# The convolution's edge correction: from a product on TensorE to an addition on GpSimd

## The chip, the cores and the metric

One core of one Trainium2 chip. The metric is the device time of one execution in microseconds; three runs of the kernel before gave 594.38, 594.84 and 595.09, so the median is 594.84 us.

The engines are called as the profile calls them: PE is TensorE, DVE is VectorE, ACT is ScalarE, POOL is GpSimd, SP is SyncE. Each runs its own queue of instructions in order, and they wait for each other by semaphores.

## The reference

For x of 16 sequences of 256 tokens by 128 features (float32) the reference computes

```python
x = x + layernorm(block(layernorm(x)))      # a selective state space block
x = x + layernorm(ffn(layernorm(x)))        # a linear layer on fp8-rounded operands
```

The part of the block that matters here is its front:

```python
xz = x @ W_in + b_in                        # 128 -> 512
x_in, z = split(xz, 2)                      # 256 and 256
xt = conv_general_dilated(x_in^T, conv_w, padding=[(3, 0)], groups=256) + conv_b   # 4 taps, causal
x_conv = silu(xt)
```

x_conv then gives B, C and delta, a scan over time with 16 states for each of the 256 channels follows, and y * silu(z) goes through W_out, a residual and a layer normalization. The bias b_in is not zero, and the convolution pads x_in (with its bias) with three zeros.

## The kernel before

**Tiling.** The 16 sequences are worked off as 8 pairs (PAIRS = 8, TOK = 512 tokens each). A pair's 256 channels lie in two halves of 128 partitions. After a prologue for pair 0 the kernel runs one slot for each pair (`slot(pr, ...)` on each engine). A slot has 16 units: a unit is one group of two states of one of the two sequences. For each unit PE makes the drive in PSUM (`drive_unit`, L1075 by a diagonal matrix from POOL, or L1072 by transposing what POOL has scaled), DVE scans it (L1297), PE transposes the states two units later (`transpose_states`, L1092), and ACT (L828) or DVE (L1320) weighs them with C; POOL's accumulating DMAs (L582) add the terms.

**Front and back in the same slot.** Between the units of slot p stand the front of pair p+1 (convolution, silu, delta, u) and the back of pair p-1 (sum of states, gate, projection, normalizations). Their places are written out by hand in four tables, POOL_STEPS, ACT_STEPS, PE_STEPS and DVE_STEPS (L86 to L94): numbers count places in a slot, two for each unit on POOL and DVE, three for each unit on ACT and PE. So `front_in=(1, 5, 20, 22)` on PE puts the convolution of half 0 into unit 0, that of half 1 into unit 1, and the two products for z into units 6 and 7.

**The convolution.** It is folded into the projection: w_tap holds W_in times each tap, and four products (L1018), each over the transposed tokens shifted by one, accumulate in one PSUM bank. A float32 product of 512 columns is two passes on PE. The bias then is one column for all tokens (in_bias = b_in times the sum of the taps, plus conv_b), which is wrong for the first three tokens of each sequence, where some taps see padding. The tile edge, 128 partitions by half by sequence by 3, holds minus the surplus. It is made once on POOL in the prologue (L664) and added in PSUM by a fifth product with the identity over 6 columns (L1023); this product signals front_full.

**Behind it.** ACT copies the bank with the bias to pre (L750, `front_xin`, places 5 and 9, the tile dt_v), signals xin_ready twice a pair, and at place 21 (unit 7) applies silu to both halves (L758, `front_silu_x`) to give xc. The same bank, fbank, serves all front and back products of a slot in turn; PE takes it again for half 1 when xin_ready shows half 0 read. Pair 0's front is in the prologue: there ACT applies silu straight from PSUM (L894).

**POOL around the change.** In a slot POOL works, at each unit n, first on the diagonal or the scaling for unit n+3 (`diag_b`, L566, or `scale_u`, L551; units 2, 6, 8, 10, 12 and 15 are scaled), then on the steps of place 2n, then on the DMA of terms of unit n-4, then on the steps of place 2n+1. The steps of the back that matter here: sum_states (L591, L593) at place 5 releases PE's transposes for back_y (L1102); back_gate (L598) at place 9 releases the output projection (L1110); back_root (L618) is at place 15.

Slot p is counted below from the pair that it scans; its front work is for pair p+1, so fronts stand in slots 0 to 6.

Of the kernel before, what the change touches and what calls it, by code (L numbers as in the profile page):

```python
# [34 lines left out]
ALU = mybir.AluOpType  # L35
# [3 lines left out]
P = 128  # L39
# [4 lines left out]
TAPS = 4  # L44
L = 256
BATCH = 16
PAIR = 2
# [35 lines left out]

POOL_STEPS = dict(front_root=(2,), front_residual=(31,), front_u=(25,), back_gate=(9,), back_affine=(18,),  # L86
                  back_sum=(25,), sum_states=(5,), back_root=(15, 22, 25))
ACT_STEPS = dict(back_h2T=(47,), front_xin=(5, 9), silu_table=(21,), front_silu=(21, 22, 23), exp_table=(23,),
                 front_norm=(12,), front_xnT=(23,), front_dt=(29, 30), front_exp=(34,), front_log=(34,),
# [7 lines left out]
def due(steps, name, at):  # L97

    return [k for k, place in enumerate(steps[name]) if place == at]
# [48 lines left out]
def nth(pair, per, k):  # L148

    return pair.v * per + k  # L150
# [21 lines left out]
def build_sandwich(nc, x, W_in, b_in, conv_w, conv_b, W_xp, b_xp, W_dt, b_dt, A_log, D_skip,  # L172
                   W_out, b_out, alpha, beta, ffn_w, ffn_b, out):
    ctx = ExitStack()
    with ctx:
# [6 lines left out]
        def sem(name):  # L182
            return ctx.enter_context(nc.semaphore(name))
# [14 lines left out]
        w_tap = sb("w_tap", [P, TAPS, DI])  # L198
# [3 lines left out]
        edge = sb("edge", [P, HALVES, PAIR, TAPS - 1])  # L202
# [11 lines left out]
        ident = sb("ident", [P, P])  # L214
# [12 lines left out]
        xnT = sb("xnT", [DM, PAIR, TAPS - 1 + L])  # L227
# [102 lines left out]
        taps_ready = sem("taps_ready")  # L330
        edge_step = sem("edge_step")
        edge_ready = sem("edge_ready")
        xc_ready = sem("xc_ready")
        sz_ready = sem("sz_ready")
        dt_ready = sem("dt_ready")
# [79 lines left out]
        def is_first(pr):  # L415
            return isinstance(pr.v, int) and pr.v == 0
# [4 lines left out]
        def front_bank(pr, k):  # L421

            if is_first(pr):
                return first_banks[k]
            return fbank[:, :]
# [79 lines left out]
        def _(pool):  # L505
# [11 lines left out]
            def front_root(pr):  # L517

                pool.wait_ge(ln1_var, nth(pr, 1, 1))
                if pr.after(1):  # L520

                    pool.wait_ge(xn_ready, nth(pr, 1, 0))
                nc.gpsimd.tensor_tensor(rstd1[:, :], var1[:, :], minus_half[:, :], ALU.pow).then_inc(ln1_rstd, 1)  # L523

            def front_residual(pr, par):
# [4 lines left out]
                if not pr.after(1):  # L530
                    pool.wait_ge(wr_loaded, 16 * 6)
                nc.gpsimd.tensor_tensor(chunks(xnb[:, par, :]), chunks(xn[:, par, :]), on_chunks(bout_r[:, :]), ALU.add)\
                    .then_inc(xnb_ready, 1)

            def front_u(pr, par):

                pool.wait_ge(delta_ready, nth(pr, 1, 1))
                d = delta[:, par, :, :, :].rearrange("p h b t -> p h (b t)")
                nc.gpsimd.tensor_tensor(u[:, :, :], d, xc[:, par, :, :], ALU.mult).then_inc(u_ready, 1)  # L539
# [81 lines left out]
            def steps_at(pr, par, at, front, back):  # L621

                nxt, npar, prv, ppar = pr.plus(1), 1 - par, pr.plus(-1), 1 - par
                if front:
                    for _ in due(POOL_STEPS, "front_root", at):
                        front_root(pr.plus(2))
                    for _ in due(POOL_STEPS, "front_residual", at):
                        front_residual(nxt, npar)
                    for _ in due(POOL_STEPS, "front_u", at):
                        front_u(nxt, npar)  # L630
                if back:
                    for _ in due(POOL_STEPS, "sum_states", at):
                        sum_states(prv, ppar)
                    for _ in due(POOL_STEPS, "back_gate", at):
                        back_gate(prv, ppar)
                    for _ in due(POOL_STEPS, "back_affine", at):
                        back_affine(prv)
                    for _ in due(POOL_STEPS, "back_sum", at):
                        back_sum(prv)
                    for k in due(POOL_STEPS, "back_root", at):  # L640
                        back_root(prv, k)
# [67 lines left out]
        def _(act):  # L709
# [41 lines left out]
                    .then_inc(xin_ready, 1)  # L751

            def front_silu_x(pr, par):
                act.wait_ge(xin_ready, nth(pr, 2, 2))
                if pr.after(2):

                    act.wait_ge(y_ready, nth(pr.plus(-2), 2, 2))
                nc.scalar.activation(xc[:, par, :, :], pre[:, :, :], ACT.Silu)\  # L758
                    .then_inc(xc_ready, 1)
# [217 lines left out]
        def _(pe):  # L977
# [32 lines left out]
            def front_in(pr, k, slot_of=None):  # L1010

                if k == 0:
                    pe.wait_ge(xnT_ready, nth(pr, 1, 1))
                bank_free(slot_of, "front_in", k)
                if k < HALVES:

                    for tap in range(TAPS):
                        nc.tensor.matmul(front_bank(pr, k), w_tap[:, tap, P * k:P * k + P],  # L1018
                                         xnT[:, :, tap:tap + L], start=(tap == 0), stop=False)
                    if k == 0 and is_first(pr):  # L1020
                        pe.wait_ge(edge_ready, TAPS + 1)
                    taken = front_bank(pr, k).rearrange("p (b t) -> p b t", b=PAIR)
                    nc.tensor.matmul(taken[:, :, 0:TAPS - 1], ident[:, :], edge[:, k, :, :], start=False, stop=True)                        .then_inc(front_full, 1)  # L1023
                else:
                    nc.tensor.matmul(front_bank(pr, k), w_in[:, P * k:P * k + P], xnT[:, :, TAPS - 1:],
                                     start=True, stop=True).then_inc(front_full, 1)
# [663 lines left out]
```

## Time and profile before

| what | value |
|---|---|
| median of 3 runs | 594.84 us (594.38 to 595.09) |
| profiled execution, its own time | 592.99 us |
| its span, first to last instruction | 591.2 us |
| PE busy | 509.0 us, 86% |
| DVE busy | 503.8 us, 85% |
| ACT busy | 435.8 us, 74% |
| POOL busy | 352.3 us, 60% |
| L1018, tap products | 112 passes, 50.4 us busy |
| L1297, scans | 256, 297.6 us busy |

Busy time of PE is modelled: passes are pipelined and a recorded pass overlaps its neighbours, so for PE the distance between starts says more than a duration. Idle time is shown in brackets behind an instruction with the one that ended it. PE's clock is granted at one of two levels and is shown as 1.00 or 0.50 (PEclk).

### The profile page before, as it was taken

The numbers are of one execution on the slowest core, as the hardware profiler recorded it, in microseconds if no ns is written. First come the engines' busy times: TensorE is split into PE (matmuls) and PEld (weight loads), VectorE is DVE, ScalarE is ACT, GpSimd is POOL, SyncE is SP. The second block draws the span as 40 slices with busy tenths as digits, with TensorE's granted clock in tenths as the row PEclk, the third lists the DMA queues.
The fourth block names the chain that finished last, engine by engine and source line by source line (L and its number), as shares of the span: only waits on it lengthen the run. The fifth ranks groups of instructions, "written<-read, shape, count | busy, mean of one in ns | idle before, by whom it ended". The sixth has DMA issues, their size and how long they took to land.

```text
span 591.2 us, 9040 instructions
## 1 busy us (share of the span) xinstructions
PE 509.0 (86%) x2879; PEld 395.6 (67%) x2879; DVE 503.8 (85%) x1023; ACT 435.8 (74%) x875; POOL 352.3 (60%) x329
## 2 busy tenths in 40 slices
PE   6999899996999989998999899988999879765292
PEld 4567687875696867776687769676777668654130
DVE  5358799989998989899898899898989999987795
ACT  3569994999489957998499949995799948730274
POOL 3055464948485866857494858586685859620154
PEclk8999999999899889998999899998999899978555
DMA  7203451234505350515123350535051614460028
GB/s 200 50 1 66 78 108 37 50 59 84 95 1 108 72 108 1 106 37 107 37 41 68 76 103 1 106 73 108 0 108 37 117 27 89 77 121 0 1 43 189
DMA packets 19918, 41.21 MB, mean 70 GB/s; under 512 B 3744, under 2 KB 10016, under 8 KB 19872
## 3 DMA queue, kind: packets, MB, share of 16 engines
q0 software_dynamic: 9936, 34.87, 31.3%
q1 hardware_dynamic: 9936, 5.78, 3.8%
q8 instruction: 23, 0.38, 0.2%
q14 instruction: 23, 0.19, 0.1%
HBM read 3.68 MB, written 2.10 MB: 10 GB/s over the span
## 4 chain that ended last, share of the span: by engine, by line
PE 52%; DVE 21%; ACT 12%; POOL 8%; issue 5%; DMA 0%; DVEq 0%; POOLq 0%; ACTq 0%
PE drive L1075 15%; PE hT L1092 10%; DVE state L1297 8%; PE fbank L1018 8%; PE fbank L1033 4%; PE drive L1072 3%; DVE acc_d L1320 3%; POOL u L539 3%; ACT term L828 2%; PE fbank L1110 2%; ACT nrm L718 2%; ACT L771 2%; POOL state L687 2%; PE fbank L1102 1%; DVE delta L1286 1%
## 5 line engine op out<-in xcount | busy, mean ns | idle before, releaser
L1297 DVE TENSOR_TENSOR_SCAN state<-decay,drive 128x512 f32<-128x512 f32 x256 | 297.6, 1204 | 25.8 <-ACT decay L807 12.6
L807 ACT ACTIVATE decay<-delta,a_neg 128x510 f32<-128x510 f32 x256 | 171.4, 730 | 26.1 <-DVE state L1297 24.2
L1092 PE MATMUL hT<-ident,state 128*128 128x128 f32 x1024 | 148.7, 282 | 21.8 <-DVE acc_d L1320 13.8
L1075 PE MATMUL drive<-diag,uT 128*128 128x256 f32 x640 | 163.6, 402 | 1.1 <-DVE uT L1497 0.8
L1092 PEld LDWEIGHTS hT<-ident,state 128*128 128x128 f32 x1024 | 122.6, 145 | 49.0 <-ACT term L828 15.8
L1075 PEld LDWEIGHTS drive<-diag,uT 128*128 128x128 f32 x640 | 124.3, 204 | 20.8 <-issue 3.9
L828 ACT ACTIVATE term<-hT,Ct 128x256 f32<-128x256 f32 x256 | 102.6, 484 | 2.6 <-PE hT L1092 2.6
L551 POOL TENSOR_TENSOR scaled<-uT,Bt 128x1024 f32<-128x1024 f32 x48 | 95.5, 1990 | 6.1 <-DVE uT L1497 4.2
L566 POOL TENSOR_SCALAR_AFFINE_SELECT diag<-Bt 128x512 f32<-128x512 f32 x80 | 59.1, 791 | 28.3 <-DVE Ct L1279 13.5
L582 POOL DMA_DIRECT2D acc<-term x64 | 61.6, 967 | 16.6 <-issue 8.7
L1320 DVE SCALAR_TENSOR_TENSOR acc_d<-hT,Ct,acc_d 128x256 f32<-128x256 f32 x160 | 66.6, 471 | 5.1 <-PE hT L1092 5.1
L1018 PE MATMUL fbank<-xnT,w_tap 128*128 128x512 f32 x112 | 50.4, 591 | 0.0
L1072 PE MATMUL drive<-ident,scaled 128*128 128x128 f32 x384 | 50.0, 273 | 0.0
L1072 PEld LDWEIGHTS drive<-ident,scaled 128*128 128x128 f32 x384 | 43.7, 142 | 0.0
L603 POOL TENSOR_TENSOR nrm<-nrm,alpha_r 128x512 f32<-128x512 f32 x7 | 8.9, 1273 | 50.6 <-ACT nrm L718 50.6
L750 ACT ACTIVATE dt_v<-fbank,in_bias 128x512 f32<-128x512 f32 x14 | 9.6, 687 | 37.5 <-PE fbank L1023 37.5
L687 POOL TENSOR_TENSOR state<-state 128x512 f32<-128x512 f32 x8 | 10.1, 1259 | 40.3 <-DVE state L1603 40.3
L1018 PEld LDWEIGHTS fbank<-xnT,w_tap 128*128 128x128 f32 x112 | 20.2, 189 | 20.4 <-issue 20.2
L523 POOL TENSOR_TENSOR rstd<-var,minus_half 128x4 f32<-128x4 f32 x9 | 9.3, 1032 | 39.5 <-DVE var L1258 39.4
L1033 PE MATMUL fbank<-xc,w_dt 128*128 128x512 f32 x56 | 26.9, 602 | 4.4 <-ACT xnT L712 4.4
L828 ACT ACTIVATE acc<-hT,Ct 128x256 f32<-128x256 f32 x64 | 25.0, 478 | 6.9 <-PE hT L1092 6.9
L591 POOL TENSOR_TENSOR acc<-acc 128x512 f32<-128x512 f32 x14 | 17.8, 1274 | 17.8 <-DVE acc_d L1320 17.8
(191 smaller groups left out, 664.2 us busy)
## 6 DMA issues: line engine op xcount, KB each, us to landing
acc<-term POOLq DMA_DIRECT2D x64, 512.0 KB, 4.7
out_dram<-x_all SPq DMA_DIRECT2D x7, 256.0 KB, 3.1
x_all<-term POOLq DMA_DIRECT2D x5, 256.0 KB, 3.9
x_all<-in_L_attn_x_dram SPq DMA_DIRECT2D x2, 256.0 KB, 3.5
state<-in_L_attn_conv_w_dram SPq DMA_DIRECT2D x1, 512.0 KB, 5.1
w_in<-in_L_attn_W_in_dram SPq DMA_DIRECT2D x1, 256.0 KB, 4.1
w_dt<-in_L_attn_W_dt_dram SPq DMA_DIRECT2D x1, 256.0 KB, 4.0
out_dram<-x_all SPq DMA_DIRECT2D x2, 128.0 KB, 2.9
```

The costliest lines, as they stand in the source:

```text
L551: nc.gpsimd.tensor_tensor(scaled[:, j % 2, :, :, :], u_t, b_t, ALU.mult).then_inc(diag_ready, 1)
L566: nc.gpsimd.affine_select(out=diag[:, n % DIAGS, :, :, :].rearrange("p c s t -> p (c s) t"), in_=b_cols, compare_op=ALU.is_equal, fill=0.0 ...
L582: pool.dma_start(acc[:, par, b, :, :, :], term[:, j % TERMS, :, :, :], accum_op=ALU.add)\
L807: last = nc.scalar.activation(decay[:, g % DECAYS, h, :, s, 1:], delta[:, par, h, :, 1:], ACT.Exp, scale=a_neg[:, h, SG * g + s:SG * g + s ...
L828: last = nc.scalar.activation(into, hT[:, ring(n, c), DI * s:DI * s + DI], ACT.Copy, scale=Ct[:, par, TC * b + c, SG * g + s:SG * g + s + 1])
L1018: nc.tensor.matmul(front_bank(pr, k), w_tap[:, tap, P * k:P * k + P], xnT[:, :, tap:tap + L], start=(tap == 0), stop=False)
L1033: last = nc.tensor.matmul(front_bank(pr, 4 + m), w_dt[:, h, P * m:P * m + P], xc[:, par, h, :], start=(h == 0), stop=(h == HALVES - 1))
L1072: last = nc.tensor.transpose(dst[:, s, P * c:P * c + P], scaled[:, MUL_U.index(n) % 2, c, s, P * h:P * h + P], ident[:, :])
L1075: last = nc.tensor.matmul(dst[:, :, P * c:P * c + P], uT[:, par, TC * b + c, P * h:P * h + P], diag[:, n % DIAGS, c, :, :], start=True, st ...
L1092: last = nc.tensor.transpose(hT[:, ring(n, c), DI * s + P * h:DI * s + P * h + P], state[:, n % STATES, h, s, P * c:P * c + P], ident[:, :])
L1297: nc.vector.tensor_tensor_scan(state[:, n % STATES, h, :, :].rearrange("p s t -> p (s t)"), decay[:, g % DECAYS, h, b, :, :].rearrange("p ...
L1320: nc.vector.scalar_tensor_tensor(out=a, in0=src, scalar=by, in1=a, op0=ALU.mult, op1=ALU.add)\
```

## The change

For pairs 1 to 7 the product with the identity (L1023) is no longer issued; the last tap product closes the accumulation and signals front_full. POOL adds edge to the first three tokens of each sequence and half in pre, in SBUF, one instruction for both halves and both sequences. It does so at place 11 of the slot (the second place of unit 5), after it has waited for both of ACT's copies, and signals the new semaphore edge_added. ACT's silu waits for that in place of xin_ready. Pair 0 stays as it was.

```diff
 
 
 
-POOL_STEPS = dict(front_root=(2,), front_residual=(31,), front_u=(25,), back_gate=(9,), back_affine=(18,),
+POOL_STEPS = dict(front_edge=(11,), front_root=(2,), front_residual=(31,), front_u=(25,), back_gate=(9,), back_affine=(18,),
                   back_sum=(25,), sum_states=(5,), back_root=(15, 22, 25))
 ACT_STEPS = dict(back_h2T=(47,), front_xin=(5, 9), silu_table=(21,), front_silu=(21, 22, 23), exp_table=(23,),
                  front_norm=(12,), front_xnT=(23,), front_dt=(29, 30), front_exp=(34,), front_log=(34,),
@@ -330,6 +330,7 @@
         taps_ready = sem("taps_ready")
         edge_step = sem("edge_step")
         edge_ready = sem("edge_ready")
+        edge_added = sem("edge_added")
         xc_ready = sem("xc_ready")
         sz_ready = sem("sz_ready")
         dt_ready = sem("dt_ready")
@@ -532,6 +533,12 @@
                 nc.gpsimd.tensor_tensor(chunks(xnb[:, par, :]), chunks(xn[:, par, :]), on_chunks(bout_r[:, :]), ALU.add)\
                     .then_inc(xnb_ready, 1)
 
+            def front_edge(pr):
+
+                pool.wait_ge(xin_ready, nth(pr, 2, 2))
+                first = pre[:, :, :].rearrange("p h (b t) -> p h b t", b=PAIR)[:, :, :, 0:TAPS - 1]
+                nc.gpsimd.tensor_tensor(first, first, edge[:, :, :, :], ALU.add).then_inc(edge_added, 1)
+
             def front_u(pr, par):
 
                 pool.wait_ge(delta_ready, nth(pr, 1, 1))
@@ -624,6 +631,8 @@
                 if front:
                     for _ in due(POOL_STEPS, "front_root", at):
                         front_root(pr.plus(2))
+                    for _ in due(POOL_STEPS, "front_edge", at):
+                        front_edge(nxt)
                     for _ in due(POOL_STEPS, "front_residual", at):
                         front_residual(nxt, npar)
                     for _ in due(POOL_STEPS, "front_u", at):
@@ -751,7 +760,7 @@
                     .then_inc(xin_ready, 1)
 
             def front_silu_x(pr, par):
-                act.wait_ge(xin_ready, nth(pr, 2, 2))
+                act.wait_ge(edge_added, nth(pr, 1, 0))
                 if pr.after(2):
 
                     act.wait_ge(y_ready, nth(pr.plus(-2), 2, 2))
@@ -1015,12 +1024,14 @@
                 if k < HALVES:
 
                     for tap in range(TAPS):
-                        nc.tensor.matmul(front_bank(pr, k), w_tap[:, tap, P * k:P * k + P],
-                                         xnT[:, :, tap:tap + L], start=(tap == 0), stop=False)
+                        last = nc.tensor.matmul(front_bank(pr, k), w_tap[:, tap, P * k:P * k + P], xnT[:, :, tap:tap + L],
+                                                start=(tap == 0), stop=(tap == TAPS - 1 and not is_first(pr)))
                     if k == 0 and is_first(pr):
                         pe.wait_ge(edge_ready, TAPS + 1)
-                    taken = front_bank(pr, k).rearrange("p (b t) -> p b t", b=PAIR)
-                    nc.tensor.matmul(taken[:, :, 0:TAPS - 1], ident[:, :], edge[:, k, :, :], start=False, stop=True)                        .then_inc(front_full, 1)
+                    if is_first(pr):
+                        taken = front_bank(pr, k).rearrange("p (b t) -> p b t", b=PAIR)
+                        last = nc.tensor.matmul(taken[:, :, 0:TAPS - 1], ident[:, :], edge[:, k, :, :], start=False, stop=True)
+                    last.then_inc(front_full, 1)
                 else:
                     nc.tensor.matmul(front_bank(pr, k), w_in[:, P * k:P * k + P], xnT[:, :, TAPS - 1:],
                                      start=True, stop=True).then_inc(front_full, 1)
```

## Rows read from the trace of the kernel before

**Rows 1.** The page: busy time, share and instructions by engine; chain that ended last.

```profile
PE 509.0 (86%) x2879; PEld 395.6 (67%) x2879; DVE 503.8 (85%) x1023; ACT 435.8 (74%) x875; POOL 352.3 (60%) x329
...
PE 52%; DVE 21%; ACT 12%; POOL 8%; issue 5%; DMA 0%; DVEq 0%; POOLq 0%; ACTq 0%
```

**Rows 2.** L1023 alone: count, min/median/max ns, first and last start.

```profile
L1023 PE MATMUL fbank<-edge,ident x28: 168/212/254, 36.4 to 418.9; 128*128 128x6 f32 x28
```

**Rows 3.** Timeline of PE, slot 4: start, us, instruction [idle before].

```profile
281.74 3.60 PE L1018 MATMUL fbank<-xnT,w_tap 128*128 128x512 f32 x8
285.18 0.28 PE L1023 MATMUL fbank<-edge,ident 128*128 128x6 f32 x2
285.32 0.64 PE L1092 MATMUL hT<-ident,state 128*128 128x128 f32 x4
...
298.08 0.60 PE L1102 MATMUL fbank<-ident,acc 128*128 128x128 f32 x4
...
315.59 1.89 PE L1075 MATMUL drive<-diag,uT 128*128 128x256 f32 x8
```

**Rows 4.** Timeline of DVE, slot 4.

```profile
285.99 1.27 DVE L1320 SCALAR_TENSOR_TENSOR acc_d<-hT,Ct,acc_d 128x256 f32<-128x256 f32 x3 [1.26 <-PE hT L1092]
...
292.74 1.22 DVE L1297 TENSOR_TENSOR_SCAN state<-decay,drive 128x512 f32<-128x512 f32 x1 [0.18 <-PE drive L1072]
...
305.57 0.69 DVE L1357 TENSOR_TENSOR res<-fbank,xnb 128x512 f32<-128x512 f32 x1
```

**Rows 5.** Timeline of POOL, slot 4.

```profile
296.59 1.27 POOL L593 TENSOR_TENSOR acc<-acc,acc_d 128x512 f32<-128x512 f32 x1
...
303.38 1.90 POOL L551 TENSOR_TENSOR scaled<-uT,Bt 128x1024 f32<-128x1024 f32 x1
...
321.99 1.28 POOL L603 TENSOR_TENSOR nrm<-nrm,alpha_r 128x512 f32<-128x512 f32 x1 [7.95 <-ACT nrm L718]
```

**Rows 6.** Busy time in one stretch: length, PE, PEld, DVE, ACT, POOL, PEclk, DMA, GB/s.

```profile
342.90:361.40 18.50, 18.50 (x94) 13.38 (x94) 18.32 (x34) 10.59 (x22) 10.55 (x11) 1.00 0.27 52
```

**Rows 7.** Timeline of PE: front work of slots 5 and 6, back_y of slot 5.

```profile
344.44 1.02 PE L1018 MATMUL fbank<-xnT,w_tap 128*128 128x512 f32 x2
...
360.93 0.66 PE L1102 MATMUL fbank<-ident,acc 128*128 128x128 f32 x4
...
408.83 1.02 PE L1018 MATMUL fbank<-xnT,w_tap 128*128 128x512 f32 x2
```

**Rows 8.** Timeline of POOL, slot 5, last sum of states.

```profile
359.60 1.27 POOL L593 TENSOR_TENSOR acc<-acc,acc_d 128x512 f32<-128x512 f32 x1
```

**Rows 9.** Timeline of DVE, slots 0 and 1.

```profile
37.69 2.33 DVE L1297 TENSOR_TENSOR_SCAN state<-decay,drive 128x512 f32<-128x512 f32 x2 [1.46 <-PE drive L1075]
...
93.23 1.27 DVE L1320 SCALAR_TENSOR_TENSOR acc_d<-hT,Ct,acc_d 128x256 f32<-128x256 f32 x3 [0.17 <-PE hT L1092]
```

**Rows 10.** Groups of POOL's instructions: busy us, mean ns, idle before.

```profile
L591 POOL TENSOR_TENSOR acc<-acc 128x512 f32<-128x512 f32 x14 | 17.8, 1274 | 17.8 <-DVE acc_d L1320 17.8
L598 POOL TENSOR_TENSOR yv<-yv,sz 128x1024 f32<-128x1024 f32 x7 | 16.6, 2370 | 5.1 <-PE drive L1075 5.1
...
L523 POOL TENSOR_TENSOR rstd<-var,minus_half 128x4 f32<-128x4 f32 x9 | 9.3, 1032 | 39.5 <-DVE var L1258 39.4
...
L664 POOL TENSOR_TENSOR edge<-cw_upto,b_minus 128x4 f32<-128x4 f32 x3 | 0.5, 201 | 0.0
```

**Rows 11.** Timeline of ACT, slot 4.

```profile
292.15 0.69 ACT L750 ACTIVATE dt_v<-fbank,in_bias 128x512 f32<-128x512 f32 x1 [0.89 <-PE fbank L1023]
...
308.78 1.06 ACT L758 ACTIVATE xc<-dt_v 128x1024 f32<-128x1024 f32 x1
```

**Rows 12.** Timeline of POOL, slot 0.

```profile
51.17 0.63 POOL L566 TENSOR_SCALAR_AFFINE_SELECT diag<-Bt 128x512 f32<-128x512 f32 x1 [2.91 <-PE drive L1075]
```

**Rows 13.** Busy time in two stretches behind a slot's last gap.

```profile
342.00:344.00 2.00, 2.00 (x12) 1.75 (x11) 2.00 (x3) 1.83 (x4) 1.12 (x2) 1.00 1.04 197
405.00:407.00 2.00, 2.00 (x8) 1.73 (x7) 2.00 (x2) 1.83 (x4) 1.12 (x3) 0.50 0.97 184
```

**Rows 14.** Timeline of PE, the last projection.

```profile
539.31 2.05 PE L1222 MATMUL drive<-w_out,yv 128*128 128x128 f32 x16 [1.64 <-DVE yv L1520]
```

## The prediction

> **What bounds the kernel now.** I read the page's busy shares and its chain of waits first. PE is busy for 86% of the span, DVE for 85%, ACT for 74%, POOL for 60%, and the chain that ended last runs over PE for 52% and over POOL for 8% [rows 1]. With two engines near 85% neither bounds alone, and a sum of shares says nothing. What counts is who waits for whom, in each slot of 64 us, around the two products that the change takes away.
>
> The timeline of PE in slot 4 (front work from 281.74 us) shows eight tap passes for half 0, the edge product, transposes of states; then a drive unit, more transposes, and the same for half 1 [rows 3]. DVE's timeline shows idle time that PE ends: 1.26 us before the accumulation at 285.99 us, whose transposed states stand behind the first edge product on PE, and 0.18 us before the scan at 292.74 us, whose drive stands right behind the second [rows 4]. Here DVE follows PE.
>
> Slot 5 differs. Its front work starts 62.70 us after slot 4's (344.44 less 281.74), slot 6's 64.39 us after that (408.83) [rows 3, 7]. Between 342.9 and 361.4 us DVE is busy for 18.32 of 18.50 us, so it leads and PE follows [rows 6]. PE's first transpose of back_y starts at 360.93 us, 0.06 us after POOL's last sum has ended (359.60 + 1.27 = 360.87): it waited for the sum [rows 7, 8]. In slot 4 the same transpose starts at 298.08 us, 0.22 us after the sum's end at 296.59 + 1.27 = 297.86: there PE's own queue was the later one, by 0.16 us [rows 3, 5].
>
> **What is removed.** An edge product is two passes of 128x6; there are 28 passes for pairs 1 to 7, with 0.17 to 0.25 us recorded for each [rows 2]. Those durations overlap their neighbours, so they are not what a product costs. That is read from starts: the first pass begins at 285.18 us, 3.44 us after the eight tap passes began, and the transposes behind it at 285.32 us [rows 3]: 0.14 us (0.138 unrounded). Without the product the transposes can start where it started. So 14 products are 1.9 us of PE's queue, 0.28 us a slot.
>
> **How much of it reaches the end.** In slots 0 to 4 and 6 it passes on whole. In slot 4 the DVE starts 0.14 us earlier at 285.99 us and is then busy up to the accumulation that releases POOL, so POOL's four sums end 0.14 us earlier, and PE could begin back_y at 297.78 us (360.93 - 360.87 = 0.06 behind the sum). PE itself comes 0.28 us earlier, at 297.80 instead of 298.08. The two just meet and no wait appears [rows 3, 5]. At 292.74 us DVE comes 0.14 us sooner and its drive 0.28 us sooner, so 0.04 us of that wait is left [rows 4]. Slots 1, 2, 3 and 6 have the same waits; the smallest is 0.17 us at 93.23 us in slot 1, which still covers 0.14. In slot 0 DVE waits 1.46 us for the drive behind the first product [rows 9]. Slot 5 gains nothing: what PE saves before 360.9 us it spends waiting for POOL's sums, which follow a DVE that the change doesn't help. Sum: 6 slots x 0.277 = 1.66 us, off the profiled 592.99 us (span 591.2 us). I take it off the median of 594.84 us too, which lies 1.85 us above the profiled run: 593.2 us.
>
> **What is added.** POOL gets seven additions of 128x12, an access of 2x2x3 elements. The trace has none of that shape. The nearest is the edge's own product of 128x4 at 0.20 us, which is the lower bound; 128x512 of sum_states takes 1.27 us, which puts 2.1 ns on each further element, so 0.22 us on twelve. The upper bound is 1.03 us, for a power of 128x4 [rows 10]. I take 0.22 us, as an addition is nearest to the product; an instruction more on POOL can't be a gain. It stands behind the scaling for unit 8 and in front of the diagonal for unit 9, the DMA of terms, the scaling for unit 10 and back_root, all delayed by it. Its own wait, for xin_ready, has long been met: in slot 4 ACT's second copy ends at 292.15 + 0.69 us and POOL gets there at 303.38 + 1.90 = 305.28 us [rows 5, 11]. What queues behind it has cover: PE begins unit 9 only at 315.59 us, 10 us later, and POOL idles 7.95 us before 321.99 us, where its delay is made good [rows 3, 5]. In slot 0 POOL idles 2.91 us right behind the place [rows 12]. Both bounds fit under these covers, so the term is nothing; with the cover gone it would be 7 x 0.22 = 1.5 us, or 7.2 us at 1.03.
>
> **The new wait.** ACT's silu of xc waits for edge_added instead of xin_ready. Behind it on ACT stand terms, the second silu of z, a table load and the copy of xnT, for which PE waits. The silu starts at 308.78 us and the edge would be in by about 305.5 us: 3.3 us of cover [rows 5, 11]. But it now hangs on POOL's queue, whose gate follows DVE's y, so this is where a longer POOL would be felt. ACT's copies out of PSUM come 0.14 us sooner; nothing waits for them but the next bank, which PE takes much later. Pair 0 keeps its products.
>
> The Trainium skill speaks against the engine: "GPSIMD Engine Reference", section 4.1 Engine selection, sends elementwise work to VectorE, GpSimd being about half as fast with two inputs. The trace agrees on the rate: 128x512 takes 1.27 us on POOL and 0.69 us on DVE [rows 4, 10]. The rule would only matter for the sum if POOL's time were on the path, and its idle time says that it isn't.
>
> **TensorE's clock** is the largest unknown. At the end of each slot PE idles for some 2 us before back_transpose. In slots 1, 2, 3, 5 and 6 the work right behind was granted 0.50 (1.2 GHz), as at 405 to 407 us; at the end of slot 4, at 342 to 344 us, it was granted 1.00 (2.4 GHz) [rows 13]. That is why slot 4 took 62.70 us and slot 5 64.39: such a stretch is worth 1.69 us, as much as the change. The change moves each of these gaps by up to 1.66 us, and I can't say how each falls. I take no net flip for the forecast, and one either way for the range. The Trainium skill, "TensorE: Matmul & The Clock Gate", Part 1, says that the monitor isn't tied to the kernel and the number of cold matmuls changes from run to run. By that, flips come without the change as well, in the kernel before too.
>
> **Rivals.**
> (a) The forecast, 593.2 us.
> (b) One more gap stays without half clock behind it: 593.2 - 1.69 = 591.5 us. For it: five of six gaps have it now, so more can be gained than lost.
> (c) The saving is eaten: because the gap of slot 4 now gets half clock (+1.69 - 1.66), or because DVE leads in every slot as in slot 5. Time 594.8 us. For it: DVE is as busy as PE [rows 1], and the margin at back_y is only 0.02 us. Against it: DVE's waits in the other slots [rows 4, 9].
> (d) Slower, by the clock: the gap of slot 4 gets half clock (+1.69) and so does the last projection at 539.31 us, 16 passes in 2.05 us now on the path at full clock [rows 14], which would take up to twice that. Together 1.69 + 2.05 - 1.66 = +2.1 us: 596.9 us. It needs both; one alone is (c).
> (e) Slower, by POOL: the addition takes over 3.3 us and holds the silu. The gate's 128x1024, the longest of POOL, takes 2.4 us in the page's groups [rows 10], so a few elements shouldn't.
>
> **How the numbers follow.** Chances: (a) 0.50, (b) 0.15, (c) 0.28, (d) 0.05, (e) 0.02. The bound of what a measurement can tell from no change, 0.2%, is 1.19 us here, a time of 593.65 us. (a) lies 0.5 us inside it, so 0.03 of (a) goes to "same". Faster 0.62, same 0.31, slower 0.07. The range takes in (b) and (c), with 0.2 us more at each end for the spread of the runs shown: 591.3 to 595.0 us.
>
> **What would show it.** The profile after should have the edge's product for pair 0 alone; transposes 3.44 us after the start of the tap passes instead of 3.58; seven POOL additions of about 0.2 us; no idle time of ACT in front of the silu of xc; DVE's idle time 0.14 us shorter both at the accumulation and at the scan; and slots of 64.1 us where half clock follows the gap. I am wrong if slots with half clock keep 64.4 us, if ACT waits for POOL at the silu, or if the number of half-clock stretches changes.

## The result and the profile after

The changed kernel took 592.12 us (median of 5 runs, 591.55 to 593.76) against 594.84 us before (5 runs, 594.38 to 595.63). The ratio is 0.9962 with a 95% interval of 0.9944 to 0.9981: 2.3 us faster, by 1.1 to 3.3 us (2.7 us between the two medians). Three variants that keep the change and add something small (two powers on POOL, shift1 on POOL, an earlier copy; all below) gave 0.9943 to 0.9952 on other occasions, so the estimates of its worth run from 2.3 to 3.4 us. All times and ratios are of executions in the usual, fast state; only two of the variant that keeps the products and adds zeros (1348 and 740 us) fell outside it, one of them the profiled one, whose trace is therefore not used.

The profiled execution took 592.68 us with a span of 591.0 us, only 0.3 us less than the profiled one of before, which was itself 1.85 us under its kernel's median. Where the rest of the gain stayed in these two profiles is part of what follows.

The page of the changed kernel, busy shares and chain that ended last (for rows 1):

```profile
PE 504.5 (85%) x2851; PEld 390.3 (66%) x2851; DVE 504.4 (85%) x1023; ACT 436.3 (74%) x875; POOL 353.6 (60%) x336
...
PE 49%; DVE 23%; ACT 12%; POOL 8%; issue 6%; DMA 0%; DVEq 0%; POOLq 0%; ACTq 0%
```

The 28 passes are gone from PE, and POOL has seven instructions more. Lines have moved: L1018 is now L1027, L1092 is L1103, L1102 is L1113, L1119 is L1130, L1262 is L1273, L593 is L600, L758 is L767. The timeline of PE in slot 3 (for rows 3):

```profile
216.84 3.60 PE L1027 MATMUL fbank<-xnT,w_tap 128*128 128x512 f32 x8
220.28 0.60 PE L1103 MATMUL hT<-ident,state 128*128 128x128 f32 x4
220.71 1.89 PE L1086 MATMUL drive<-diag,uT 128*128 128x256 f32 x8
...
228.50 1.89 PE L1086 MATMUL drive<-diag,uT 128*128 128x256 f32 x8
...
231.10 1.89 PE L1086 MATMUL drive<-diag,uT 128*128 128x256 f32 x8
232.83 0.65 PE L1113 MATMUL fbank<-ident,acc 128*128 128x128 f32 x4
```

The transposes start 3.44 us after the taps, as worked out. But back_y starts 15.99 us after the front's start where it took 16.34 (298.08 - 281.74): 0.35 us less, not 0.28. The four transposes now take 220.71 - 220.28 = 0.43 us to the next instruction. Behind the product they took 285.79 - 285.32 = 0.47 us; this is the line that follows them in slot 4 of the kernel before:

```profile
285.79 1.89 PE L1075 MATMUL drive<-diag,uT 128*128 128x256 f32 x8
```

So a product costs 0.14 us itself and some 0.035 us in what follows, 0.35 us a slot for two.

DVE, POOL and ACT of the same slot (for rows 4, 5 and 11):

```profile
220.92 1.27 DVE L1331 SCALAR_TENSOR_TENSOR acc_d<-hT,Ct,acc_d 128x256 f32<-128x256 f32 x3 [1.09 <-PE hT L1103]
...
227.49 1.22 DVE L1308 TENSOR_TENSOR_SCAN state<-decay,drive 128x512 f32<-128x512 f32 x1
228.63 0.23 DVE L1273 SCALAR_TENSOR_TENSOR shift<-mv,rstd 128x4 f32<-128x4 f32 x1
```

```profile
231.50 1.27 POOL L600 TENSOR_TENSOR acc<-acc,acc_d 128x512 f32<-128x512 f32 x1
...
238.18 1.90 POOL L558 TENSOR_TENSOR scaled<-uT,Bt 128x1024 f32<-128x1024 f32 x1
240.03 0.21 POOL L540 TENSOR_TENSOR dt_v<-dt_v,edge 128x12 f32<-128x12 f32 x1
```

```profile
243.58 1.06 ACT L767 ACTIVATE xc<-dt_v 128x1024 f32<-128x1024 f32 x1
```

DVE's idle time at the accumulation fell by 0.17 us (1.26 to 1.09), and that at the scan is gone. POOL's last sum ends at 232.77 us and PE starts back_y 0.06 us later, as close behind as in slot 5 of before, where PE waited for the sum. But PE shows no idle time in front of it either: the eight passes ahead of it take 232.83 - 231.10 = 1.73 us, as the same group does at 228.50. The two meet, and the margin that PE's queue had over POOL's sums is used up. The addition is in by 240.24 us, 3.3 us before the silu, and ACT shows no idle time in front of it.

Behind the gaps at the ends of slots (for rows 13; busy time in stretches, PEclk third from the end):

```profile
149.00:151.00 2.00, 2.00 (x7) 1.73 (x6) 2.00 (x3) 1.83 (x4) 1.15 (x3) 0.50 1.03 195
214.00:216.00 2.00, 2.00 (x6) 1.57 (x5) 2.00 (x4) 1.32 (x2) 1.84 (x2) 0.50 0.96 178
277.00:279.00 2.00, 2.00 (x13) 1.75 (x11) 2.00 (x2) 1.83 (x4) 1.14 (x3) 1.00 0.99 188
340.00:342.00 2.00, 2.00 (x8) 1.64 (x7) 2.00 (x3) 1.83 (x4) 1.14 (x3) 0.50 1.03 197
405.00:407.00 2.00, 2.00 (x6) 1.49 (x5) 2.00 (x4) 1.33 (x2) 1.79 (x2) 0.50 0.94 174
468.00:470.00 2.00, 2.00 (x13) 1.75 (x11) 2.00 (x2) 1.83 (x4) 1.13 (x3) 1.00 0.98 186
480.00:482.00 2.00, 2.00 (x10) 1.91 (x9) 2.00 (x2) 1.19 (x4) 1.92 (x2) 0.50 0.00 0
```

Four of the six gaps are followed by 0.50, where five were before. The seventh row is a half-clock stretch at 480 us; in the profile before PE had full clock there.

Slot lengths from the starts of the tap products, in us (f: full clock behind the slot's last gap):

| kernel | slot 0 | 1 | 2 | 3 | 4 | 5 | sum | half clock behind the 6 gaps |
|---|---|---|---|---|---|---|---|---|
| before | 56.02 | 64.02 | 64.37 | 64.38 | 62.70 f | 64.39 | 375.86 | 5 |
| changed | 55.65 | 64.01 | 64.08 | 62.38 f | 64.56 | 64.09 | 374.76 | 4 |

Each slot can be cut at the end of its gap, where back_transpose starts. Here are slots 4 and 5 of before, then slots 4 and 5 of the changed kernel:

```profile
340.63 0.63 PE L1119 MATMUL fbank<-ident,h 128*128 128x128 f32 x4 [1.98 <-ACT uT L793]
403.51 0.63 PE L1119 MATMUL fbank<-ident,h 128*128 128x128 f32 x4 [1.97 <-ACT uT L793]
```

```profile
338.30 0.63 PE L1130 MATMUL fbank<-ident,h 128*128 128x128 f32 x4 [1.97 <-ACT uT L802]
402.38 0.63 PE L1130 MATMUL fbank<-ident,h 128*128 128x128 f32 x4 [1.97 <-ACT uT L802]
```

The same cut in all slots that have a gap, in us:

| stretch | slot 1 | 2 | 3 | 4 | 5 | 6 |
|---|---|---|---|---|---|---|
| before, front to back_transpose | 58.86 | 58.88 | 58.89 | 58.89 | 59.07 | 58.88 |
| changed, front to back_transpose | 58.57 | 58.59 | 58.57 | 59.07 | 58.60 | 58.56 |
| before, back_transpose to next front | 5.15 | 5.49 | 5.49 | 3.81 f | 5.32 | |
| changed, back_transpose to next front | 5.44 | 5.49 | 3.81 f | 5.49 | 5.49 | |

The first two rows are the change's own effect. A slot is 0.29 to 0.32 us shorter, except the one behind a gap with full clock: that is 59.07 us long with the products and without them. Together with the 0.37 us of slot 0, slots 0 to 6 are 1.9 us shorter up to the gap. The last two rows are the clock. A gap with full clock saves 1.68 us, and half clock does not always cost that much: in slot 1 of before it sets in 0.53 us after back_transpose, and the stretch takes 5.15 us; in the changed kernel it sets in 1.10 us after it, and the stretch takes 5.44. So slot 1's 0.29 us are lost behind its gap, and the whole slot looks unchanged (64.02 and 64.01).

The changed kernel's sixth gap has full clock too: its back_transpose starts at 466.43 us, 1.28 us earlier than the 467.71 us of before. Then the stretch at 480 us takes the lead back: back_y in slot 7 starts at 486.47 us, before at 486.51. So in this one pair of executions the 1.9 us were there and were lost to the clock.

The granted clock of every execution is on record, and from it the time that half clock took off, (1 - clock) times the span. The kernel before lost 44.8 us on average over 66 executions, the changed one 43.4 over 5, its variants with no addition, two powers, shift1 on POOL and the earlier copy 41.4 to 42.4 over 6 to 11 each. The two kernels that keep the products (zeros added, shift1 on POOL) lost 44.7 and 44.4. Not all of this lies where PE is waited for, but the difference of 1.4 to 3.4 us makes it likely that the clock has a part in the gain of the medians as well.

### The profile page after: what moved, and what is told of

Same layout as the page of the kernel before. It is cut to its first block, busy times and chain, and to the rows that moved or that the text cites. A ratio compares the mean times of both kernels' runs of the same rounds, so it can differ in the third digit from the quotient of the medians.

```text
span 591.0 us, 8991 instructions
## 1 busy us (share of the span) xinstructions
PE 504.5 (85%) x2851; PEld 390.3 (66%) x2851; DVE 504.4 (85%) x1023; ACT 436.3 (74%) x875; POOL 353.6 (60%) x336
## 4 chain that ended last, share of the span: by engine, by line
PE 49%; DVE 23%; ACT 12%; POOL 8%; issue 6%; DMA 0%; DVEq 0%; POOLq 0%; ACTq 0%
PE drive L1086 15%; PE hT L1103 10%; DVE state L1308 9%; PE fbank L1027 7%; PE fbank L1044 4%; DVE acc_d L1331 4%; PE drive L1083 3%; POOL u L546 3%; ACT term L837 2%; PE fbank L1121 2%; ACT nrm L727 2%; ACT L780 2%; POOL state L696 2%; PE fbank L1113 1%; DVE delta L1297 1%
## 5 line engine op out<-in xcount | busy, mean ns | idle before, releaser
L1103 PE MATMUL hT<-ident,state 128*128 128x128 f32 x1024 | 148.6, 282 | 23.3 <-DVE acc_d L1331 15.3
L1086 PE MATMUL drive<-diag,uT 128*128 128x256 f32 x640 | 160.9, 397 | 1.1 <-DVE uT L1508 0.8
L1103 PEld LDWEIGHTS hT<-ident,state 128*128 128x128 f32 x1024 | 122.5, 145 | 54.4 <-DVE acc_d L1331 17.3
L1086 PEld LDWEIGHTS drive<-diag,uT 128*128 128x128 f32 x640 | 122.4, 201 | 20.4 <-issue 4.4
L573 POOL TENSOR_SCALAR_AFFINE_SELECT diag<-Bt 128x512 f32<-128x512 f32 x80 | 59.4, 796 | 27.0 <-DVE Ct L1290 13.3
L1027 PE MATMUL fbank<-xnT,w_tap 128*128 128x512 f32 x112 | 50.4, 591 | 0.0
L1027 PEld LDWEIGHTS fbank<-xnT,w_tap 128*128 128x128 f32 x112 | 20.3, 189 | 20.4 <-issue 20.2
```

Source lines behind the costliest of these rows:

```text
L573: nc.gpsimd.affine_select(out=diag[:, n % DIAGS, :, :, :].rearrange("p c s t -> p (c s) t"), in_=b_cols, compare_op=ALU.is_equal, fill=0.0 ...
L1027: last = nc.tensor.matmul(front_bank(pr, k), w_tap[:, tap, P * k:P * k + P], xnT[:, :, tap:tap + L], start=(tap == 0), stop=(tap == TAPS - ...
L1086: last = nc.tensor.matmul(dst[:, :, P * c:P * c + P], uT[:, par, TC * b + c, P * h:P * h + P], diag[:, n % DIAGS, c, :, :], start=True, st ...
L1103: last = nc.tensor.transpose(hT[:, ring(n, c), DI * s + P * h:DI * s + P * h + P], state[:, n % STATES, h, s, P * c:P * c + P], ident[:, :])
```

## Experiments

**Each half of the change alone.** The product goes and nothing is added:

```diff
-                nc.gpsimd.tensor_tensor(first, first, edge[:, :, :, :], ALU.add).then_inc(edge_added, 1)
+                pool.sem_inc(edge_added, 1)
...
-                act.wait_ge(edge_added, nth(pr, 1, 0))
+                act.wait_ge(xin_ready, nth(pr, 2, 2))
```

> The product is gone for pairs 1 to 7 and nothing is added on POOL in its place (so the first three tokens of those pairs lack their correction); ACT's silu waits for xin_ready as before. Theory Q (the gain is PE's queue time of 14 products, and POOL's addition and the new wait are hidden): as the changed kernel, 592.1 us, within 0.6 us. Rival P (POOL's addition or the wait costs something that ate part of the gain): faster than the changed kernel by up to 7 x 0.21 = 1.5 us, 590.6 us.

Measured: 592.2 us, ratio to before 0.9948 (0.9930 to 0.9965). In its profile the slots are 58.55 to 58.57 us long up to back_transpose (59.08 behind full clock), within 0.03 us of the changed kernel's.

The products stay, and POOL adds zeros, with the new wait:

```diff
-                nc.gpsimd.tensor_tensor(first, first, edge[:, :, :, :], ALU.add).then_inc(edge_added, 1)
+                nc.gpsimd.tensor_tensor(first, first, none[:, :, :, :], ALU.add).then_inc(edge_added, 1)
```

> The products stay, and POOL adds a tile of zeros at place 11 with the same wait of ACT. Theory Q: as the kernel before, 594.8 us, within 0.6 us. Rival P: slower by up to 1.5 us, 596.3 us. Rival W (the gain came with the moved wait or with shifted half-clock stretches, not with the products): faster than before, near 592 to 593 us.

Measured: 594.28 us, ratio 0.9989 (0.9969 to 1.0008). Both halves agree with theory Q: the gain comes with the product's removal, and the addition and its wait cost nothing that can be measured.

**The product twice.**

```diff
+                    if not is_first(pr):
+                        nc.tensor.matmul(taken[:, :, 0:TAPS - 1], ident[:, :], none[:, k, :, :], start=False, stop=False)
                     nc.tensor.matmul(taken[:, :, 0:TAPS - 1], ident[:, :], edge[:, k, :, :], start=False, stop=True)
```

> The kernel before with two edge products a half for pairs 1 to 7, the added one over zeros. Theory Q with 0.14 us a product: 12 of 14 on the path, +1.7 us, 596.5 us; were all 14 on it, 596.8 us. By the measured gain of 2.3 to 2.7 us, if that is the true size of a product (0.16 to 0.19 us): 597.1 to 597.5 us. Rival C (the gain is mostly a matter of where half-clock stretches fall): anything from 593 to 598 us, with a number of half-clock stretches unlike the kernel before's.

Measured: 602.29 us, ratio 1.0118 (1.0094 to 1.0142): 7 us more, beyond every number given. PE, and then DVE and POOL in slots 5 and 4 of this kernel:

```profile
353.60 0.28 PE L1026 MATMUL fbank<-none,ident 128*128 128x6 f32 x2
353.74 0.37 PE L1027 MATMUL fbank<-edge,ident 128*128 128x6 f32 x2
353.96 0.63 PE L1096 MATMUL hT<-ident,state 128*128 128x128 f32 x4
...
366.94 0.60 PE L1106 MATMUL fbank<-ident,acc 128*128 128x128 f32 x4
...
369.09 0.66 PE L1106 MATMUL fbank<-ident,acc 128*128 128x128 f32 x4 [0.67 <-DVE yv L1330]
```

```profile
297.31 1.19 DVE L1266 SCALAR_TENSOR_TENSOR shift<-mv,rstd 128x4 f32<-128x4 f32 x1
```

```profile
295.86 1.27 POOL L593 TENSOR_TENSOR acc<-acc 128x512 f32<-128x512 f32 x1 [2.15 <-DVE acc_d L1324]
297.21 1.27 POOL L595 TENSOR_TENSOR acc<-acc,acc_d 128x512 f32<-128x512 f32 x1
```

The second product costs 0.22 us (353.74 to 353.96), more than the first. The weight loads bear on why:

```profile
353.17 0.19 PEld L1026 LDWEIGHTS fbank<-none,ident 128*128 128x128 f32 x1 [0.24 <-issue]
353.60 0.19 PEld L1026 LDWEIGHTS fbank<-none,ident 128*128 128x128 f32 x1 [0.24 <-issue]
353.71 0.30 PEld L1027 LDWEIGHTS fbank<-edge,ident 128*128 128x128 f32 x2
```

The first pass has its weights from 353.17 us, loaded beside the last tap pass, and the next pass starts 0.03 us behind it. Of the other three each starts with its own load, and what follows comes 0.11 us behind. That the loads set this pace was not tested. 12 second products are 2.7 us. The rest is another matter: the operation for shift1, 128x4, takes 1.19 us in five slots and 0.14 us in slot 3. In the profile before it takes 0.14 us at the same place:

```profile
292.65 1.27 POOL L591 TENSOR_TENSOR acc<-acc 128x512 f32<-128x512 f32 x1 [2.15 <-DVE acc_d L1320]
294.00 1.27 POOL L593 TENSOR_TENSOR acc<-acc,acc_d 128x512 f32<-128x512 f32 x1
```

```profile
293.88 0.14 DVE L1262 SCALAR_TENSOR_TENSOR shift<-mv,rstd 128x4 f32<-128x4 f32 x1
```

There it starts at the end of one POOL addition (293.92 us) and ahead of the next (294.00 us). With two products it starts 0.10 us into the next and ends with it. In the changed kernel it comes before the end of the first and takes 0.23 us. The Trainium skill, "SBUF — State Buffer", Who interferes with whom, says that a DVE instruction with two SBUF inputs and a GpSimd instruction that reads SBUF exclude each other for the whole length of the one that came first. The traces agree: 1.19 us is what was left of POOL's 1.27.

**That operation moved off DVE**, with two products, as a test of that reading:

```diff
                 nc.gpsimd.tensor_tensor(rstd1[:, :], var1[:, :], minus_half[:, :], ALU.pow).then_inc(ln1_rstd, 1)
+                pool.wait_ge(ln1_rstd, nth(pr, 1, 1))
+                nc.gpsimd.tensor_tensor(shift1[:, :], mv[:, :, 0], rstd1[:, :], ALU.mult).then_inc(ln1_mean, 1)
+                pool.wait_ge(ln1_mean, nth(pr, 1, 1))
+                nc.gpsimd.tensor_scalar(shift1[:, :], shift1[:, :], -1.0, None, ALU.mult).then_inc(ln1_shift, 1)
...
-                    for _ in due(DVE_STEPS, "front_shift", at):
-                        front_shift(pr.plus(2))
```

> The kernel with two products a half (602.3 us), and the small operation that makes shift1 (128x4, DVE place 4) moved to POOL as two operations behind front_root. Theory L (most of the 7 us of the doubled product came from this DVE operation, which reads two SBUF tensors and stood 1.19 us in five slots where POOL was at work, against 0.14 us in the kernel before): five slots x 1.05 us come off again, 597.0 us, that is 12 x 0.22 us less a few tenths over the kernel before. Rival (the added product itself costs the 7 us by way of PE's queue or the clock): stays at 602 us.

Measured: 597.51 us, ratio 1.0044 (1.0023 to 1.0066); 4.8 of the 7 us come off. PE in slot 5, where the second transposes of back_y now come 1.45 us after the first instead of 2.15 and wait for nothing:

```profile
366.01 0.60 PE L1111 MATMUL fbank<-ident,acc 128*128 128x128 f32 x4
366.45 1.04 PE L1101 MATMUL hT<-ident,state 128*128 128x128 f32 x8
367.46 0.66 PE L1111 MATMUL fbank<-ident,acc 128*128 128x128 f32 x4
```

That is 0.70 us a slot, 3.5 us for five, of the 1.05 that the operation itself got shorter. The two profiled executions differ by 3.9 us (602.21 and 598.34), the medians by 4.8. The rest is not explained by a run; the clock differs too (at 490 us it was 0.50 with the operation on DVE and 1.00 without), but behind the gaps it was half in five of six with it and in all six without.

The same move in the changed kernel and in the kernel before:

> The changed kernel with the same move of shift1 to POOL. Theory L: the operation took 0.23 us (0.33 in one slot) there, so 7 x 0.2 us of DVE goes, but DVE waits for PE behind it, so -0.0 to -1.0 us: 591.6 us, and the spread of the runs gets smaller since nothing is left to collide at that place. Rival: slower by POOL's two operations in front of the diagonal of unit 5: +0.5 us.

> The kernel before with shift1 made on POOL. In the profiled run of before the DVE operation for shift1 starts 0.04 us ahead of the end of one POOL addition and fits into the gap to the next (0.14 us long, in slots 1 to 4 and 6). Theory L+ (in other executions of before it misses that gap in some slots and stands about 1 us, which makes the wide spread, 592.5 to 597.7 us, and a part of the measured gain): the spread narrows to some 3 us and the median falls by about 1 us to 1.5 us, 593.9 us, so that the change on this ground (592.1 us with shift1 on POOL) is worth 1.7 us. Rival (the miss never happens; the products are worth 2.3 to 3 us): stays at 595.3 us.

Measured: 592.12 us, ratio 0.9943 (0.9922 to 0.9964), and 594.51 us, ratio 1.0001 (0.9988 to 1.0015). So the idea that the kernel before often loses time at this place, and that the change gained by leaving it, fails: moving the operation is worth nothing that these runs show to either. The spread of before got narrower (593.0 to 595.3 us against 592.8 to 596.4 on the same occasion), which is little to go by.

**The addition on DVE.**

```diff
-POOL_STEPS = dict(front_edge=(11,), front_root=(2,), ...
+POOL_STEPS = dict(front_root=(2,), ...
...
-DVE_STEPS = dict(front_stats=(1,), ...
+DVE_STEPS = dict(front_edge=(11,), front_stats=(1,), ...
...
+                dve.wait_ge(xin_ready, nth(pr, 2, 2))
+                nc.vector.tensor_tensor(first, first, edge[:, :, :, :], ALU.add).then_inc(edge_added, 1)
```

> The changed kernel with the addition on DVE (place 11 of its slot) in place of POOL. Theory Q: DVE follows PE by 0.15 to 1.3 us of idle time in most slots, so an addition of about 0.17 us is mostly hidden: +0.2 to +0.6 us over the changed kernel, 592.3 to 592.7 us. If DVE is on the path behind the accumulation in each slot (its place is just before the idle time at the y of half 0): +7 x 0.17 = 1.2 us, 593.3 us.

Measured: 598.41 us, ratio 1.0059 (1.0036 to 1.0082). That is 6.3 us over the changed kernel, five times the dearest number given. DVE and POOL in slot 3:

```profile
241.81 1.06 DVE L1272 TENSOR_TENSOR dt_v<-dt_v,edge 128x12 f32<-128x12 f32 x1
```

```profile
240.95 1.89 POOL L552 TENSOR_TENSOR scaled<-uT,Bt 128x1024 f32<-128x1024 f32 x1
242.79 0.64 POOL L567 TENSOR_SCALAR_AFFINE_SELECT diag<-Bt 128x512 f32<-128x512 f32 x1
```

Both inputs of the addition lie in SBUF, and it ends when POOL's scaling does (240.95 + 1.89 = 242.84 us). It takes 1.06 us in six slots and 0.15 us in slot 0, where POOL was idle. I had priced it at 0.17 us, by a DVE operation with one input. Up to back_transpose slots 1 to 6 are 59.3 us long, 4.0 us more together than in the changed kernel. Half clock stands behind all six gaps instead of four, which adds 1.7 us in slots 1 to 5. So I put some two thirds of the 6.3 us down to the addition's wait and most of the rest to the clock.

**POOL's cover.** Two and five idle powers of 128x4 ahead of the addition:

```diff
                 pool.wait_ge(xin_ready, nth(pr, 2, 2))
+                for k in range(2):          # 5 in the other
+                    nc.gpsimd.tensor_tensor(idle_work[:, k, :], half[:, :], minus_half[:, :], ALU.pow)
```

> The changed kernel with two idle powers of 128x4 (2 x 1.03 us) in POOL's queue right before the addition. The addition then ends some 2.1 us later, still before the silu's turn on ACT (3.3 us of cover worked out ahead). Theory Q: no change from the changed kernel, 592.1 us within 0.6. Rival (POOL's queue or the shared port is on the path there): up to +14 us.

> The same with five idle powers, 5.15 us. The addition ends 5.2 us later, 1.9 us after the silu's turn on ACT in slots 1 to 6 (slot 0 has more room). Theory Q: 6 x 1.9 = +11 us, 603.5 us, with ACT idle before the silu by about 1.9 us. If the cover is larger than worked out: less, and no such idle time. A price of 5.15 x 7 = 36 us would mean that POOL was on the path all along.

Measured: 592.51 us, ratio 0.9952 (0.9934 to 0.9969), so 2 us more on POOL cost nothing; and 602.31 us, ratio 1.0105 (1.0078 to 1.0133), 10.2 us over the changed kernel. POOL and ACT with five of them:

```profile
242.84 4.92 POOL L541 TENSOR_TENSOR idle_work<-half,minus_half 128x4 f32<-128x4 f32 x5
247.74 0.20 POOL L543 TENSOR_TENSOR dt_v<-dt_v,edge 128x12 f32<-128x12 f32 x1
```

```profile
247.97 1.06 ACT L770 ACTIVATE xc<-dt_v 128x1024 f32<-128x1024 f32 x1 [1.47 <-POOL dt_v L543]
```

4.92 us less 1.47 of wait make 3.4 us of cover, where 3.3 was worked out, and the wait sits where the prediction put it. The six waits add up to 8.8 us of the 10.2. That the two come so close is partly luck: up to back_transpose slots 1 to 6 are 13.3 us longer together than in the changed kernel, and the clock gave a part back, since only one of the six gaps had half clock behind it.

**The gap filled.** ACT's second copy of uT goes ahead of the normalization, which frees the bank early, and PE transposes the identity into it while it waits:

```diff
-                 front_uT=(42, 46), back_norms=(30, 40, 45))
+                 front_uT=(42, 45), back_norms=(30, 40, 45))
...
-                pe.wait_ge(h2_ready, nth(pr, 1, 1))
                 bank_free(slot_of, "back_transpose")
+                if slot_of is not None and slot_of[1]:
+                    keep_warm(fbank, 14)
+                pe.wait_ge(h2_ready, nth(pr, 1, 1))
```

> The changed kernel with ACT's second copy of uT ahead of the normalization (place 45) and 14 transposes of the identity into the free bank, 1.5 us of filling, in PE's gap in front of back_transpose. Theory C (the gap brings the half-clock stretch behind it, 1.5 to 1.7 us a slot in five or six of the slots): no stretch at 0.50 behind the gaps, slots of 62.4 us, about 4 x 1.7 = 7 us faster than the changed kernel, 585 us. Since DVE leads in slots without half clock, it could be 1 us less. Rival (the clock in this stretch costs nothing in the end, or falls by something else): 592 us.

> The changed kernel with ACT's second copy of uT at place 45 alone, without the filling. It tells the two edits of the filled kernel apart. Theory C: half-clock stretches stay, and the time with them, 592.1 us within 1 us (the transposes of back_transpose start up to 0.3 us sooner). If the order of ACT were what counts: as the filled kernel.

> The kernel before with the same filling. Theory C with DVE leading in every slot that has full clock: then the products cost little, and this kernel is slower than the changed kernel with filling by 0.28 us in slot 0 and up to 0.15 us in each other slot, 0.3 to 1.2 us: 586 us. If the products are worth 0.28 us in each slot whatever leads: 1.9 us slower than the changed kernel with filling, 587 us.

Measured: the changed kernel with filling 587.56 us, ratio to before 0.9882 (0.9862 to 0.9903); with the earlier copy alone 591.41 us, ratio 0.9950 (0.9931 to 0.9970); the kernel before with filling 589.46 us, ratio 0.9911 (0.9893 to 0.9928). PE of the filled kernel, and one of six stretches behind the gaps, all at 1.00:

```profile
397.08 0.60 PE L1103 MATMUL hT<-ident,state 128*128 128x128 f32 x4
397.57 1.75 PE L1182 MATMUL fbank<-ident 128*128 128x128 f32 x14
399.15 0.61 PE L1132 MATMUL fbank<-ident,h 128*128 128x128 f32 x4
```

```profile
402.00:404.00 2.00, 2.00 (x12) 1.58 (x11) 2.00 (x4) 1.33 (x2) 1.54 (x2) 1.00 1.06 197
```

Of the twelve gaps in the two filled kernels none has half clock behind it. The kernel with five powers on POOL says the same from another side: in its slots 1 to 3 the gap is only 0.3 us, because PE waits earlier in the slot, and the clock behind the gap is 1.00. But a gap is not always followed by half clock: its slots 4 to 6 have gaps of 1.97 us, and only the first of them was. So without the gap there was no half clock behind it, and with it there mostly was.

Filling is worth 3.9 us over the earlier copy alone, less than 4 x 1.7, since with full clock everywhere the slots are 62.9 us long, not 62.4. It is the fastest version, 0.8% under the changed kernel.

The slot lengths of the other kernels, as above (in the row of five powers the gaps of slots 1 to 3 are 0.3 us long, all others some 2 us, or 1.4 us with the earlier copy):

| kernel | slot 0 | 1 | 2 | 3 | 4 | 5 | sum | half clock behind the 6 gaps |
|---|---|---|---|---|---|---|---|---|
| no addition | 55.61 | 64.06 | 62.37 f | 64.56 | 62.35 f | 64.32 | 373.28 | 4 |
| two powers on POOL | 55.61 | 64.06 | 62.41 f | 64.58 | 62.38 f | 64.34 | 373.39 | 4 |
| changed, shift1 on POOL | 55.61 | 64.06 | 64.05 | 62.37 f | 64.57 | 62.39 f | 373.06 | 4 |
| changed, earlier copy | 55.64 | 64.01 | 62.42 f | 64.57 | 62.38 f | 64.37 | 373.38 | 4 |
| before, shift1 on POOL | 56.01 | 64.36 | 64.36 | 62.66 f | 64.48 | 64.36 | 376.23 | 5 |
| two products | 56.46 | 64.96 | 63.82 f | 64.81 | 65.43 | 65.15 | 380.64 | 5 |
| two products, shift1 on POOL | 56.46 | 64.29 | 64.57 | 64.70 | 64.79 | 64.80 | 379.61 | 6 |
| addition on DVE | 55.62 | 64.83 | 64.83 | 64.81 | 64.82 | 64.82 | 379.71 | 6 |
| five powers on POOL | 55.62 | 64.09 f | 64.64 f | 64.64 f | 66.32 | 65.48 f | 380.78 | 1 |
| changed, filled | 55.63 | 62.39 f | 62.88 f | 62.89 f | 62.86 f | 62.88 f | 369.52 | 0 |
| before, filled | 56.01 | 62.67 f | 62.87 f | 62.88 f | 62.86 f | 62.89 f | 370.18 | 0 |

## Why the prediction came out right, and where it did not

The forecast was 593.2 us and the measured time 592.12 us, inside the range. The sum's 1.66 us lies inside the measured interval, 1.1 to 3.3 us, but below every estimate of the gain (2.3 to 3.4 us). Two things are missing from it, a little in the product's price and more in the clock.

**The product's price** was set too low: 0.14 us from starts, 0.175 us with what it slows behind it (back_y 0.35 us earlier in a slot instead of 0.28). DVE's idle time shows the same: 0.17 and 0.18 us less where 0.14 was forecast.

**How much reaches the end** was right in kind. Slot 0 and five of the six slots behind it pass the saving on, and the slot behind a gap with full clock keeps nothing: it takes 16.49 us to back_y and 59.07 us to back_transpose in both kernels, since DVE leads there. The filled kernels show the same: their slot 1 takes 58.07 us to back_transpose without the products and 58.37 with them, and from slot 2 on, behind full clock, both take 58.5 to 58.6. By the two profiles the products' own worth is 1.9 us, where 1.66 was forecast. The lengths of whole slots hide this, because the clock behind the gaps moved the other way in slots 1 and 5.

**The clock** is where the step "I take no net flip for the forecast" failed, and the prediction itself had named a changed number of half-clock stretches as a sign of being wrong. Both profiles without the change have half clock behind five of six gaps. The changed kernel and the four variants of it that leave the slots' lengths nearly alone have it behind four. Rival (b), with a chance of 0.15, is the nearest to what happened. That the forecast still fell into the range is the range's doing, not the sum's. The prediction also priced a flip too high: full clock behind a gap saves 1.68 us, but in the changed kernel the next slot is then 0.50 us longer (59.07 instead of 58.57), so it is worth 1.2 us.

That shorter slots move the gaps and so change the count is my reading; the runs show the counts and the price, not the cause. The other counts do not decide it. With longer slots half clock followed five gaps (two products), all six (two products with shift1 on POOL, addition on DVE), and one of six (five powers on POOL). Even with nothing changed the clock varies: over 66 executions the kernel before was granted 0.918 to 0.929, and those at 0.921 took 597.0 us on average, those at 0.926 594.2. This is what the prediction cited the Trainium skill for ("TensorE: Matmul & The Clock Gate", Part 1). So one profile of each kernel is thin ground for a count, and how much of the gain beyond 1.9 us is the clock's stays open.

**POOL's term** held: 0.213 us for the addition (0.22 taken), nothing on the path, 3.4 us of cover (3.3 taken). The rule of the Trainium skill, "GPSIMD Engine Reference", section 4.1 Engine selection, was set aside for POOL's idle time alone. That was right in direction, but the prediction had not seen the stronger reason. Had the rule been followed, the kernel would have been 6.3 us slower, and not the 1.2 us at most that I gave for it: the addition waits for POOL. Rival (c)'s remark that the margin at back_y is 0.02 us was borne out: PE's queue and POOL's sums now meet there.

The gap of slot 4 did get half clock, as rivals (c) and (d) have it, but the gaps of slots 3 and 6 lost theirs, and the last projection kept full clock, so neither came about. Rival (e)'s wait was made on purpose with five powers and costs what its mechanism says.

## What to carry to other kernels

Price a tiny product by the distance between starts, including what runs right behind it; six columns cost 0.14 us and 0.035 us more behind them, and two products in a row cost more than twice one. When clock stretches move, cut each slot at its gap: the part in front of it shows the change, the part behind it the clock. Before moving a small operation to another engine, ask which of its inputs lie in SBUF and what POOL does at that moment: the same addition cost nothing on POOL and 6 us on DVE, where it stood for POOL. And where a loop has one idle gap of PE a turn, look at the granted clock behind it first: filling the gap was worth more than the change studied here.

## What the runs showed of the hardware that was not expected

A DVE operation of 128x4 with two SBUF inputs took 0.14 us between two POOL additions and 1.19 us when it started 0.1 us into one. A second 128x6 product behind a first cost 0.22 us, the first 0.14. An idle gap of 1.4 to 2 us in PE was followed by half clock in four to six of six slots, in the kernel with five powers on POOL in one of three, and never with 14 transposes in it.

Half clock in the middle of a slot cost next to nothing, unlike behind the gap. The profile before has it from 264.4 us in slot 3 and nowhere in front of the gap in slot 1, and the two slots take 58.89 and 58.86 us to back_transpose. In the kernel before with filling, half-clock stretches stayed elsewhere, one at 477 us:

```profile
477.00:479.00 2.00, 2.00 (x6) 1.61 (x5) 1.61 (x3) 2.00 (x5) 1.92 (x3) 0.50 0.00 0
```

The changed kernel with filling had 1.00 there. That fits the part of their 1.9 us of difference that slots 0 to 5 (0.66 us) do not show, but no run tests it.
